# A three-layer interaction kernel: the order of work on its first two pairs is changed

**Profile.** One profiled execution on the slowest core, in us unless ns is written; L12 is line 12 of the kernel. 1 busy time (PEld: TensorE's weight loads), 2 busy tenths in 40 slices (PEclk: granted clock), 3 DMA queues, 4 the chain that ended last, 5 costly groups with the idle time before them and its releaser, 6 DMA issues.

```text
span 1042.0 us, 16507 instructions
## 1 busy us (share of the span) xinstructions
PE 1034.3 (99%) x4804; PEld 346.2 (33%) x4804; DVE 949.2 (91%) x536; ACT 764.4 (73%) x1293; POOL 877.5 (84%) x211
## 2 busy tenths in 40 slices
PE   8999999999999999999999999999999999999998
PEld 3333333333333333333333333333333333333332
DVE  5899998999989989899898989999899998998986
ACT  1777768778687877878777787776877878787782
POOL 3997978789787896978969788797878979789695
PEclk9999999999999999999999999999999999999999
DMA  9999096591967839478385974928869196792500
GB/s 239 250 256 268 22 236 148 134 237 38 229 141 160 193 94 233 97 180 209 86 185 119 217 171 106 225 70 195 183 142 234 37 230 135 165 212 67 119 1 8
DMA packets 67440, 163.36 MB, mean 157 GB/s; under 512 B 27936, under 2 KB 28192, under 8 KB 67360
## 3 DMA queue, kind: packets, MB, share of 16 engines
q1 hardware_dynamic: 66304, 160.49, 66.2%
q10 hardware_dynamic: 1056, 1.84, 0.7%
HBM read 160.69 MB, written 9.96 MB: 164 GB/s over the span
## 4 chain that ended last, share of the span: by engine, by line
PE 98%; DVE 1%; DMA 1%; ACTq 0%; issue 0%; ACT 0%; DVEq 0%
PE acc L634 97%; PE acc L658 1%; DMA w0t_sb<-w0t 1%; PE xk L650 0%; DVE zv L431 0%; DVE zv L410 0%; PE xk L667 0%; ACTq L211 0%; DVE sums L374 0%; ACTq L591 0%; ACT act_sb L488 0%; ACTq L590 0%; ACTq L589 0%; DVE rows L380 0%; DVEq L424 0%
## 5 line engine op out<-in xcount | busy, mean ns | idle before, releaser
L345 POOL TENSOR_TENSOR zp<-x0rot,half 128x2048 f32<-128x2048 f32 x192 | 871.8, 4571 | 150.4 <-ACT half L503 134.4
L410 DVE TENSOR_TENSOR zv<-x0rot,xk 128x2048 f32<-128x2048 f32 (+1 forms) x410 | 883.0, 2202 | 73.9 <-ACT xk L503 56.3
L634 PE MATMUL acc<-zv,w_sb 128*64 128x512 f32 x3160 | 712.1, 593 | 0.6 <-DVE zv L410 0.6
L634 PEld LDWEIGHTS acc<-zv,w_sb 128*64 128x64 f32 x3160 | 226.0, 137 | 454.1 <-issue 397.7
L634 PE MATMUL acc<-zp,w_sb 128*64 128x512 f32 x1536 | 362.4, 592 | 0.0
L503 ACT COPY xk<-act_sb 32x512 f32<-32x512 f32 x504 | 292.7, 581 | 67.3 <-DVE zv L410 61.3
L503 ACT COPY half<-act_sb 32x512 f32<-32x512 f32 x504 | 310.6, 616 | 7.8 <-ACT act_sb L488 0.9
L488 ACT ACTIVATE act_sb<-acc 128x512 f32<-128x512 f32 x96 | 57.3, 597 | 179.2 <-PE acc L634 171.5
L634 PEld LDWEIGHTS acc<-zp,w_sb 128*64 128x64 f32 x1536 | 111.4, 137 | 218.2 <-issue 216.5
L532 ACT COPY xk<-half 128x512 f32<-128x512 f32 x126 | 69.8, 587 | 1.5
L374 DVE TENSOR_REDUCE sums<-act_sb 128x32 f32<-128x512 f32 x96 | 65.0, 678 | 5.5 <-ACT act_sb L488 5.5
(11 more groups left out here) (15 smaller groups left out, 11.4 us busy)
## 6 DMA issues: line engine op xcount, KB each, us to landing
x0rot<-x_twice SPq DMA_DIRECT2D x380, 256.0 KB, 7.9
x0rot<-x_twice SPq DMA_DIRECT2D x254, 128.0 KB, 8.4
x0rep<-xt SPq DMA_DIRECT2D x126, 128.0 KB, 2.8
x_twice<-xt SPq DMA_DIRECT2D x64, 128.0 KB, 10.2
out<-rows SPq DMA_DIRECT2D x124, 12.0 KB, 6.5
x0rot<-x_twice ACTq DMA_DIRECT2D x4, 256.0 KB, 9.4
w_sb<-w SPq DMA_DIRECT2D x2, 512.0 KB, 15.9
x0rep<-xt ACTq DMA_DIRECT2D x2, 128.0 KB, 2.7
```

Source lines behind the costliest of these rows:

```text
L345: i = nc.gpsimd.tensor_tensor(zp[:, zi], x0rot[:, slot, CH * c:CH * c + CH, :], half1[:, o % 2, :].unsqueeze(1).to_broadcast([128, CH, PAI ...
L410: i = nc.vector.tensor_tensor(zv[:, z % NZV, 0:na], x0rot[:, slot, a:a + na, :], xk[:, :].unsqueeze(1).to_broadcast([128, na, PAIRW]), ALU ...
L634: last = nc.tensor.matmul(acc[half_of(w, k)][K * blk:K * blk + K, :], lhsT, z[:, i, BLK * blk:BLK * blk + BLK], start=first, stop=end)
```

**Timings so far.**

| what | value |
|---|---|
| time, median of 3 runs | 1043.97 us (1043.03 to 1044.12) |
| the profiled execution | 1043.84 us, span 1042.0 us |
| PE busy in the span | 1034.3 us (99%) |
| DVE / ACT / POOL busy | 949.2 / 764.4 / 877.5 us |
| PE busy, 0 to 30 us (seven stretches) | 26.3 us of 30 |
| PE busy, 30 to 100 us (three stretches) | 70.0 us of 70 |
| PE busy, 1000 to 1042 us | 37.97 us of 42 |

**Reference program.**

```python
B, M, D = (2048, 32, 16)
xk = x0 = embeddings                       # (2048, 32, 16), float32
outs = []
for W in (W0, W1, W2):                     # (32, 32, 64), (32, 64, 64), (32, 64, 64)
    xk = relu(einsum('bmd,bhd,mhk->bkd', x0, xk, W))
    outs.append(sum(xk, axis=2))
return concatenate(outs, axis=1)           # (2048, 192)
```

**Modification.** The rotations are made in other places of `pick`, so that two successive ones use rows 0 to 63 and rows 64 to 127; their order and that of the units changes; the last unit of pair 0 is made on POOL; W0's two halves are added behind the first two products; the warm-up calls go from six rounds to five; and the loads of both pairs are shared between the SP and ACT queues.

```diff
-PICK_PARTS = [(0, 2), (2, A0)]
-WARM = 6
+PICK = [(0, 1), (2, 3), (4,)]
+WARM = 5
...
-        pick = sb("pick", [2 * M, A0, Q, M])
+        pick = sb("pick", [128, len(PICK), Q, M])
...
 unit_made:
+            if (p, a) == (0, A0 - 1):
+                eng.wait_ge(unit4_made, 1)
...
 SP:
-            load_rep(sp, 1, 1)
-            make_twice(1)
+            load_rep(sp, 1, 1, range(2))
             wait_twice(0)
             for g in (2, 0):
                 load_group(sp, 0, 0, g, range(2))
+            make_twice(1)
             sp.dma_start(w_sb[1][:], w1).then_inc(w12_landed[1], 16)
-            load_group(sp, 0, 0, 1, range(2))
-            for g in (3, 4):
-                load_group(sp, 0, 0, g)
+            for g in (1, 3, 4):
+                load_group(sp, 0, 0, g, range(2))
             wait_twice(1)
             for g in range(len(LOADS)):
-                load_group(sp, 1, 1, g)
+                load_group(sp, 1, 1, g, range(2))
...
 POOL, behind pick and spread (pick is now made in 15 selects of 64x128):
+            pool.wait_ge(rep_landed[0], 16 * Q)
+            pool.wait_ge(x_landed[0][2], 16 * Q)
+            nc.gpsimd.tensor_tensor(zv[:, 2, 0, :], x0rot[:, 0, A0 - 1, :], x0rep[:, 0, :], ALU.mult).then_inc(unit4_made, 1)
...
 DVE:
-            nc.vector.memset(act_sb[:, 1, :], 0.0).then_inc(warm_made, 1)
-            dve.wait_ge(w0_landed, 64)
-            nc.vector.tensor_tensor(w0_sb[:], w0_sb[:], w0t_sb[:], ALU.add).then_inc(w0_summed, 1)
+            nc.vector.memset(act_sb[:, 1, 0:BLK // 2], 0.0).then_inc(warm_made, 1)
...
-                for a in range(A0):
-                    first_unit(0, a)
+                first_unit(0, 0)
+                first_unit(0, 1)
+                dve.wait_ge(w0_landed, 64)
+                nc.vector.tensor_tensor(w0_sb[:], w0_sb[:], w0t_sb[:], ALU.add).then_inc(w0_summed, 1)
+                first_unit(0, 2)
+                first_unit(0, 3)
                 first_unit(1, 0)
                 first_unit(1, 1)
                 sum_over_d(w, 0)
...
 ACT, first_period:
-                act.wait_ge(zv_ready, len(VEC_CHUNKS0))
+                act.wait_ge(zv_ready, len(VEC_CHUNKS0) - 1)
+                act.wait_ge(unit4_made, 1)
+                act.sem_inc(zv_ready, 1)
                 act.sem_inc(xk0_ready[0], 1)
                 relu(When(0), 0)
+                load_group(act, 1, 1, 2, range(2, Q))
                 act.wait_ge(xk1_ready, 1)
...
                 last.then_inc(half1_ready, 1)
+                for g in (3, 4):
+                    load_group(act, 1, 1, g, range(2, Q))
...
 ACT, ahead of first_period:
+            load_rep(act, 1, 1, range(2, Q))
             act.wait_ge(twice_made[0], 32)
-            for g in (2, 0, 1):
+            for g in (2, 0, 1, 3, 4):
                 load_group(act, 0, 0, g, range(2, Q))
+            act.wait_ge(twice_made[1], 32)
+            for g in (0, 1):
+                load_group(act, 1, 1, g, range(2, Q))
             first_period()
...
 PE, turn:
-                                            pick[M * blk:M * blk + M, a, :, :],
-                                            x0rep[M * blk:M * blk + M, p, BLK * blk:BLK * blk + BLK], start=True, stop=True)
+                    at = 64 * PICK[i].index(a) + M * blk
+                    last = nc.tensor.matmul(turn_buf[buf][:, BLK * blk:BLK * blk + BLK], pick[at:at + M, i, :, :],
+                                            x0rep[at:at + M, p, BLK * blk:BLK * blk + BLK], start=True, stop=True)
...
 PE, first_period (after):
+                pe.wait_ge(pick_made, 7)
                 turn(0, 0)
                 turn(0, 1)
+                pe.wait_ge(pick_made, 13)
                 turn(0, 2)
+                turn(0, 3)
                 pe.wait_ge(w0_summed, 1)
                 unit(0, 0)
+                turn(1, 0)
+                turn(1, 1)
                 unit(0, 1)
                 turn(1, 2)
+                turn(1, 3)
+                for a in (2, 3, 4):
+                    unit(0, a)
+                pe.wait_ge(pick_made, 16)
+                turn(1, 4)
                 pe.wait_ge(spread_made, 5)
                 pe.wait_ge(act_ready[0], 1)
                 unit_made(pe, 1, 1)
                 spread_half(1, xk1, xk1_ready)
                 unit_made(pe, 1, 3)
                 spread_half(0, xk0[1], xk0_ready[1])
+                for a in range(A0):
+                    unit(1, a)
```

More of the change, by code:

```diff
@@ L187, in build @@
         out_stored, end_stored = sem("out_stored"), sem("end_stored")
-        warm_made = sem("warm_made")
+        warm_made, unit4_made = sem("warm_made"), sem("unit4_made")
         pick_made, spread_made = sem("pick_made"), sem("spread_made")
@@ L193, in unit_made @@
         def unit_made(eng, p, a):
-            if a % 2 == 0 and a < A0 - 1:
+            if (p, a) == (0, A0 - 1):
+                eng.wait_ge(unit4_made, 1)
+            elif a % 2 == 0 and a < A0 - 1:
                 eng.wait_ge(half_made, 2 * p + a // 2 + 1)
@@ L316, in _ @@
             nc.gpsimd.memset(w0t_sb[:], 0.0).then_inc(w0_zeroed, 1)
[L318 to L324, removed]
+            nc.gpsimd.memset(pick[:], 0.0).then_inc(pick_made, 1)
+            made = 1
+            for i, rots in enumerate(PICK):
+                for base in (-32, 0, 32):
+                    for upper, a in enumerate(rots):
+                        at = pick[64 * upper:64 * upper + 64, i]
+                        pool.wait_ge(pick_made, made)
+                        nc.gpsimd.affine_select(out=at, in_=at, compare_op=ALU.not_equal, fill=1.0, base=base - Q * a,
+                                                pattern=[[-1, Q], [-1, M]], channel_multiplier=1).then_inc(pick_made, 1)
+                        made += 1
+            pool.wait_ge(pick_made, made)
             nc.gpsimd.memset(spread[:], 0.0).then_inc(spread_made, 1)
@@ L422, in first_unit @@
                 dve.wait_ge(rep_landed[p], 16 * Q)
[L423 to L428, removed]
+                dve.wait_ge(turned, sum(TURNS[:p]) + a + 1)
+                x = turn_buf[TURN_BUF[p][a]][:, :]
                 if a % 2 == 0 and z >= NZV:
@@ L648, in turn @@
                     unit_made(pe, *users[-1])
+                i = next(i for i, rots in enumerate(PICK) if a in rots)
                 for blk in range(2):
-                    last = nc.tensor.matmul(turn_buf[buf][:, BLK * blk:BLK * blk + BLK],
-                                            pick[M * blk:M * blk + M, a, :, :],
-                                            x0rep[M * blk:M * blk + M, p, BLK * blk:BLK * blk + BLK], start=True, stop=True)
+                    at = 64 * PICK[i].index(a) + M * blk
+                    last = nc.tensor.matmul(turn_buf[buf][:, BLK * blk:BLK * blk + BLK], pick[at:at + M, i, :, :],
+                                            x0rep[at:at + M, p, BLK * blk:BLK * blk + BLK], start=True, stop=True)
                 last.then_inc(turned, 1)
@@ L681, in first_period @@
                 warm()
-                pe.wait_ge(pick_made, 4)
+                pe.wait_ge(pick_made, 7)
                 turn(0, 0)
                 turn(0, 1)
-                pe.wait_ge(pick_made, 8)
+                pe.wait_ge(pick_made, 13)
                 turn(0, 2)
+                turn(0, 3)
                 pe.wait_ge(w0_summed, 1)
                 unit(0, 0)
-                turn(0, 3)
+                turn(1, 0)
+                turn(1, 1)
                 unit(0, 1)
[L691 to L695, removed]
-                turn(1, 2)
+                turn(1, 2)
+                turn(1, 3)
[3 more added lines that the diff above has]
+                turn(1, 4)
                 pe.wait_ge(spread_made, 5)
@@ L700, in first_period @@
                 spread_half(1, xk1, xk1_ready)
[L701 to L704, removed]
                 unit_made(pe, 1, 3)
                 spread_half(0, xk0[1], xk0_ready[1])
-                unit(1, 3)
-                unit(1, 4)
+                for a in range(A0):
+                    unit(1, a)
                 pe.wait_ge(w12_landed[1], 16)
```

**Estimate beforehand.** TensorE was taken to bound the kernel from 28.88 us on. Copy at 17 us, four issues to 19.5, table load, relu near 20.8, then 9.3: layer 1 near 30.1, 1.2 us later, so 1045.2 us, range 1042.4 to 1048.0.

**After the run.** Slower: a run takes 0.71% more time than it did.

The changed kernel took 1051.17 us (median of 4 runs, 1050.15 to 1051.75) against 1043.76 us before: 7.4 us more, ratio 1.0071 (95% interval 1.0053 to 1.0088). In the profiled executions the span went from 1042.0 to 1049.3 us, and the last relu from 1038.02 to 1045.23 us.

A forecast was written before the change was run, and what follows sets the result against it.

The forecast's parts named there:

- The forecast's 0.85 us for one rotation: Rotations on TensorE before layer 1: two share the array, so up to four times about 0.85 us go, some lost.
- behind the relu less is left, about 9.3 us: First relu to layer 1: a sum 0.7, two products 1.2, spread 1.1, five units 4.3, small latencies; 9.3 us, was 11.6.
- loads and later stages keep up; the run moves by the same amount: From layer 1's start at 28.88 us: TensorE never pauses, so the run shifts as that start does, 1.2 us later.

**Why the prediction was wrong.**

The forecast was 1045.2 us, slower by 0.1%, range 1042.4 to 1048.0; measured were 1051.2. The direction held; two steps failed.

**What held.** The kernel is bound by TensorE, which runs nearly without a pause from the start of layer 1 (in the changed kernel 219.99 of the 220 us from 30 to 250). The first product was to start about 2 us earlier: 7.07 instead of 8.92 us. Two of the rotations that TensorE makes were to share its array: with the loads as before the first two took 1.14 us together, where one alone takes 1.13. (The forecast's 0.85 us for one rotation is not what its row gives: 2.84 us for three are 0.95.) TensorE was to finish the first pair's last unit near 18.2 us: it did at 18.66. ScalarE was to wait until about 17 us for the second pair's copy in DRAM: its first load behind that wait went out at 17.13 us. Four issues and a table load that was no longer hidden were to follow, relu near 20.8 us: it ran at 20.45, since an issue took 0.45 and not 0.62 us.

**The step "behind the relu less is left, about 9.3 us".** This is the time from the first relu to the start of layer 1. It was 12.4 us (20.45 to 32.82). The sum counted matmuls at full speed. TensorE had stood still for 4.4 us ahead of them, and its granted clock was 0.63 and 0.51 in the two stretches from 22 to 30 us: the five units of the second pair took 6.0 us instead of 4.4. The forecast named the lower clock as a risk and gave it no time. With matmuls put into the pause the clock stayed at 1.00, and the stretch from the last rotation to layer 1 took 6.4 instead of 9.8 us. Taking the 3.4 us off leaves 9.0 us behind the relu, near the forecast, partly by luck: the forecast's sum had two products and a spread there, and the trace has one product and then the last rotation, which that sum left out, beside the spread. The Trainium skill, page TensorE: Matmul & The Clock Gate, section What's actually happening, says that "the default state is throttled, and activity releases the throttle"; the trace agrees, with 1.00 before the pause and 0.51 behind it.

**The step "loads and later stages keep up; the run moves by the same amount".** The start moved by 3.9 us, the run by 7.4. The rest was lost in the loop, whose code is the same: at the head of its second to fifth trip ScalarE stood still for 3.1 us while two packets of the instruction queue were moved. About 2.2 us of that fit into its idle time, and TensorE came 0.7 to 0.9 us later each time, 3.3 us in all. The change had put 17 more instructions ahead of ScalarE's loop. The proof is the kernel before with 17 idle instructions there and nothing else: 1046.8 us, 3.0 us slower, with the same four waits. With 40 they were 2.2 us long, with one packet each, and the time stayed at 1044.1. The Trainium skill, page Runtime: NRT & Kernel Launch, section Instruction fetch mechanics, says that "a taken branch whose target isn't in the current 2-page window forces a DMA fetch of the target page before execution can continue". The trace agrees as far as it goes: in each kernel with the waits of 3.1 us the instruction queue moved 54 packets instead of 34, two of them within each wait. Where the pages' borders lie in this program it doesn't show, and one forecast made from this rule failed: the changed kernel with 140 more idle instructions ahead of the loop was to have no waits, and had four of 2.1 to 2.3 us.

**The main cause**, then, is the new loads on ScalarE's queue. With all loads as before and the rest of the change kept, the kernel was as fast as before (1044.1 us, ratio 0.9998, 0.9985 to 1.0010), so the loads cost 7.0 us, in two ways. The first is at the start. Their wait stands ahead of the first relu, which ran at 20.45 us and at 18.22 with the loads as before; TensorE's pause was 4.4 us and not 2.6, its clock was lower for longer, and layer 1 began at 32.82 us and not at 29.07. With that wait and the two groups of loads behind it put behind the relu, the kernel took 1047.5 us, 3.7 us less. The second is that their instructions shift ScalarE's loop: 3.3 us, of which as many idle instructions alone gave 3.0. The two runs that change nothing but ScalarE's program so account for 6.7 of the 7.0 us.

The rest of the change brought nothing, although its parts did what they should. It leaves TensorE without work for 2.6 us ahead of the last rotation, which waits for the relu, the sum and a product, and the clock is 0.59 in the 4 us from 22 on. From that rotation to layer 1 it takes 8.3 us, 1.9 us more than with a clock of 1.00. That this is what cancels the gain is inferred from these two traces; no run had the loads as before and the pause filled.

**What to carry to other kernels.**

A load that an in-order engine issues brings its wait along: put it behind the work on the critical path, or on an engine that has nothing to do. Count a pause of TensorE twice, once for itself and once for the lower clock that can follow; a new order that ends the early work sooner, but leaves a pause behind it, can lose what it saved. And where an engine runs a loop, compare its idle time at the head of the trips before and after a change, even one that is far from the loop: here instructions added ahead of it made every later trip wait.

**What was not expected of the hardware.**

- A wait for instructions at a loop's head came and went with the number of instructions ahead of a loop of 362 on ScalarE: none with 68 (and with 69), four of about 3.1 us with 85, four of 2.2 us with 108, four of 2.1 to 2.3 us with 225. The waits of about 3.1 us hold two packets of the instruction queue each, the shorter ones one.
- A pause of 2.64 us of TensorE was followed by 4 us with a granted clock of 0.59, one of 4.38 us by 8 us with 0.63 and 0.51. In one execution (with ScalarE's wait behind the relu) the clock was 0.57 from 10 to 14 us, and since its first matmul TensorE had stood still for 0.6 us at the longest.
- Two rotations, four calls on four different sets of 32 rows, took 1.14 us together; one, two calls on two such sets, takes 1.13 us.
